# Expert rows written back to their tokens by indirect writes; a separate order of work for each stretch of slots

## The chip, the cores and the metric

One Trainium2 chip, one of its cores, float32 throughout. The metric is the device time of one execution in microseconds. The kernel before took 1560.17 us, the median of 3 runs (1556.99 to 1563.42).

## The reference, cut to what matters

x is (2, 2048, 128). After a layer norm, xn goes two ways. One is a gated delta rule of 8 heads (state 128x128 per head and batch), then Wo, a residual, a layer norm and an MLP (128 to 512 to 128, exact GELU). The other is a mixture of 32 experts: sigmoid scores, the best 4 of 8 groups, the best 6 experts in them, weights normalised and times 2.5, plus a shared expert.

```python
def expert_step(acc, inp):
    gu, dn, c = inp
    g = xf @ gu[:I].T
    u = xf @ gu[I:].T
    o = jax.nn.silu(g) * u @ dn.T
    return (acc + c[:, None] * o, None)
...
xn = _layernorm(x, axis=-1)
s = _L0_attn_ref(xn, ...)
g = _silu(_L0_ffn_ref(xn, ...))
x = x + s * g
```

## The kernel before, in words

**Slots.** The 4096 tokens are 32 tiles of 128 (the two batches alternate); a tile has two halves of four heads, so there are 64 groups. The kernel is one software pipeline over slots: slot s starts group s and, at fixed lags, works on earlier ones. In slot s the delta rule projects q, k and v (`project_q`, L749), takes SiLU on ScalarE, squares, sums them on VectorE (`sums`, L1663), makes inverse norms on GpSimd (`norms`, L1996 to L2000), scales on VectorE (`hats`), transposes and multiplies on TensorE (`turn_k`, `turn_q`, `products`) and masks the products with the decays (`products` of VectorE, L1688), which frees the two PSUM banks `psA` for slot s+1. `scale_k` on GpSimd (L2006) makes `kdec` from k and a norm. `causal` on GpSimd (L2012) masks the decays, `exp_D` on ScalarE (L1236) takes their exponentials after loading its table (L1128).

**Block inverse.** Every second slot, the diagonal 16x16 blocks of a tile's two groups go through DRAM to other partitions (`blocks_to_partitions`, L502 and L505 on SP), 30 dependent steps on VectorE invert them (`block_rows`, L1649 and L1653), and they come back (`inverses_in_place`, L511 and L518). Three slots after its own (LAGB) a group goes on from there: `first_P` (L799), `first_T`, `second_P`, `second_T`, `last_P`, `last_W`, with `first_Q`, `first_TW`, `second_TW` (L1710 is a copy in it) on VectorE. The recurrence (`rec_KS`, `rec_R`, `rec_U`, `rec_out`, `rec_dS`, `rec_S`) follows at LAGC = 4, the MLP (`fin_x1` to `fin_s`; `fin_rsqrt` on GpSimd, `fin_h0` L1765) at LAGF = 6, its result going to DRAM as `s_scratch`.

**Stretches of slots.** Slots 0 to 7 also normalise the input in chunks and route: VectorE chooses experts and counts them (`groups_scored` to `placed`), so that each (token, choice) has a row in `xs_scratch`, sorted by expert and padded to 128 rows per expert tile (224 tiles, zeroed at the start by 14 DMAs). In slots 7 to 21 GpSimd scatters xn there, 192 indirect DMAs of 128 rows (`scatter`, L1962), 13 a slot, while the shared expert runs. In slots 24 to 51 the experts run, two batches of four tiles a slot: `load_rows` and `load_experts` (SP), `moe_T`, `moe_G` (L903), `moe_hT`, `moe_Y` on TensorE through one PSUM bank, copies and SiLU on ScalarE, `moe_h` (L1741) on VectorE; `moe_y` leaves the result in `ey`, which `store_batch` (SP) stores to `ys_scratch`. From slot 54 on, two tiles a slot are finished: `gather` on GpSimd (L1972) fetches the six expert rows of each of 128 tokens in 6 indirect DMAs, `load_again` (SP) fetches x, `s_scratch` and the shared expert's rows, and VectorE adds them up by `mixing` (6 steps, L1791), then `gate_silu` and `fin_out` (L1778, L1782), then the store.

**Order.** Every engine takes its instructions in the order in which they are written. Each has one loop over all slots with an order for even and one for odd slots; the functions of a stretch stand in it behind a test of the slot. GpSimd's is

```python
for s in range(NSLOTS):
    if s % 2 == 0:
        ...
        norms(s)
        ...
        causal(s); causal(s + 1)
        for i in scattered_at(s, 0): scatter(i)
        for t in finals_at(s + 1)[0:1]: gather(t)
        for t in finals_at(s + 1)[1:2]: gather(t)
        scale_k(s)
```

Constants: 64 groups, SCAT0 = 7, MOE0 = 24, MOEN = 28, `fslot(t)` = max(54 + t/2, 2t + 8).

## Time and profile before

| | |
|---|---|
| runs, median (lowest to highest) | 1560.17 us (1556.99 to 1563.42) |
| profiled execution | 1556.32 us |
| its span, first to last instruction | 1554.5 us |
| TensorE (PE), weight loads (PEld) busy | 1323.6 us (85%), 1135.4 us (73%) |
| VectorE (DVE), ScalarE (ACT), GpSimd (POOL) busy | 1103.9 us (71%), 789.7 us (51%), 703.6 us (45%) |
| mean granted clock of TensorE | 0.933 |

A row of groups names the line, engine, operation and tiles, the number of instructions, then their busy time in all and the mean of one in ns, then the idle time of the engine just before them and what ended it. Shares over the whole span mix stretches with different limits, so the rows below are cut by stretch. SPq is the queue of DMA issues of SyncE (SP). The span of an indirect DMA on POOL is the time in which its descriptors are made, not that of the transfer.

### The profile page before, as it was taken

Reading aid. Unit: us, or ns where it says so; the run is one execution under the profiler, and the core shown is the slowest. Engines: PE = TensorE matmul, PEld = TensorE weight load, DVE = VectorE, ACT = ScalarE, POOL = GpSimd, SP = SyncE. Lnnn points to the kernel's source line nnn. Section 1 sums busy time; section 2 is a strip of 40 time slices with the busy share of each in tenths; the row PEclk is TensorE's granted clock in tenths of the full one; section 3 lists DMA queues with packets and bytes.
Section 4 is the critical chain, followed back from the end, with each engine's and each line's share of the span. In section 5 each row is a group of like instructions: output and inputs, shape, how many; then the busy total and the mean of one; then the engine's idle time right before and its main releaser. Section 6 shows DMA issues by size and latency. Waiting matters only on the chain.

```text
span 1554.5 us, 33261 instructions
## 1 busy us (share of the span) xinstructions
PE 1323.6 (85%) x11285; PEld 1135.4 (73%) x11286; DVE 1103.9 (71%) x3134; ACT 789.7 (51%) x1606; POOL 703.6 (45%) x832
## 2 busy tenths in 40 slices
PE   3685578888888889999999999999999987878772
PEld 2564467777777778888888888888888776667662
DVE  4469887877667667666666666666666778988864
ACT  2563245544455555555666666655566545455231
POOL 2421128788778851212212212122211477777766
PEclk8677889999999999999999999999999999999885
DMA  5931103323322324554545445455453243444333
GB/s 160 390 101 44 36 18 91 77 75 81 86 67 84 86 57 116 147 144 129 131 129 149 134 124 136 128 146 143 130 130 99 63 95 88 97 102 99 82 86 84
DMA packets 281945, 169.65 MB, mean 109 GB/s; under 512 B 126321, under 2 KB 256818, under 8 KB 279858
## 3 DMA queue, kind: packets, MB, share of 16 engines
q1 hardware_dynamic: 267474, 127.66, 32.7%
q0 software_dynamic: 12288, 25.19, 5.6%
q10 hardware_dynamic: 2016, 14.68, 2.3%
q8 instruction: 91, 1.49, 0.4%
q14 instruction: 76, 0.62, 0.1%
HBM read 110.54 MB, written 56.89 MB: 108 GB/s over the span
## 4 chain that ended last, share of the span: by engine, by line
PE 40%; POOL 19%; DVE 18%; issue 9%; DMA 4%; SPq 3%; ACT 1%; POOLq 0%; DVEq 0%; ACTq 0%
POOL xs_scratch L1962 10%; PE psA L749 5%; POOL region L1972 3%; PE psM L903 3%; DVE blkT L1653 3%; DVE blkP L1649 3%; PE psM L915 3%; PE psB L806 3%; PE psB L799 2%; POOL rn L1998 2%; SPq L518 2%; PE psC L866 2%; PE psC L876 2%; PE psC L877 2%; PE psA L789 2%
## 5 line engine op out<-in xcount | busy, mean ns | idle before, releaser
L749 PE MATMUL psA<-wqkv_sb,nT 128*128 128x512 f32 x384 | 204.0, 635 | 24.5 <-DVE MA L1688 23.0
L1962 POOL DMA_INDIRECT xs_scratch<-xn,row x192 | 191.7, 998 | 58.5 <-issue 55.6
L1972 POOL DMA_INDIRECT region<-ys_scratch,row x192 | 186.9, 974 | 57.5 <-issue 54.4
L2006 POOL TENSOR_TENSOR kdec<-qk,rn 128x512 f32<-128x512 f32 x64 | 68.1, 1065 | 287.3 <-PE psC L885 286.6
L1698 DVE TENSOR_TENSOR Qm<-psB,level 128x512 f32<-128x512 f32 x64 | 44.1, 689 | 111.8 <-PE psB L799 111.6
L1263 ACT ACTIVATE U<-psC 128x512 f32<-128x512 f32 x64 | 38.2, 597 | 165.5 <-PE psC L866 165.5
L1653 DVE TENSOR_TENSOR blkT<-blkT,blkP 64x15 f32<-64x15 f32 (+7 forms) x480 | 106.0, 221 | 16.5
L1649 DVE TENSOR_TENSOR blkP<-blkM,blkT 64x15 f32<-64x15 f32 (+7 forms) x480 | 105.7, 220 | 15.3
L769 PE MATMUL psA<-ident,hat 128*128 128x128 f32 x512 | 84.4, 291 | 31.7 <-DVE hat L1668 30.2
L1998 POOL TENSOR_TENSOR rn<-rn,nhalf 128x8 f32<-128x8 f32 x64 | 107.1, 1674 | 5.3
L789 PE MATMUL psA<-kT 128*128 128x128 f32 x512 | 106.7, 291 | 1.8 <-ACT qT L1244 1.8
L876 PE MATMUL psC<-qgT,S 128*128 128x128 f32 x512 | 106.6, 292 | 1.1 <-ACT U L1263 1.0
L1996 POOL TENSOR_SCALAR rn<-ssq 128x8 f32<-128x8 f32 x64 | 15.4, 241 | 203.2 <-DVE ssq L1663 199.2
L749 PEld LDWEIGHTS psA<-wqkv_sb,nT 128*128 128x128 f32 x384 | 64.7, 197 | 58.4 <-issue 26.3
L877 PE MATMUL psC<-MA,U 128*128 128x128 f32 x512 | 105.0, 289 | 0.0
L799 PEld LDWEIGHTS psB<-base,MA 128*128 128x128 f32 x512 | 67.7, 199 | 49.9 <-DMA base<-inverted_scratch 32.3
L1663 DVE TENSOR_REDUCE ssq<-hat 128x8 f32<-128x1024 f32 x64 | 77.8, 1215 | 36.8 <-ACT hat L1214 36.8
L790 PE MATMUL psA<-qT,kT 128*128 128x128 f32 x512 | 101.6, 281 | 0.0
L806 PE MATMUL psB<-Qm,base 128*128 128x128 f32 x512 | 76.5, 296 | 22.4 <-DVE Qm L1698 22.4
L1723 DVE SCALAR_TENSOR_TENSOR R<-psC,dec,v 128x128 f32<-128x128 f32 x256 | 71.6, 342 | 30.6 <-PE psC L855 30.6
L1688 DVE TENSOR_TENSOR MA<-psA,decay 128x512 f32<-128x512 f32 x128 | 84.5, 684 | 10.5 <-ACT decay L1236 6.5
L799 PE MATMUL psB<-base,MA 128*128 128x128 f32 x512 | 72.9, 288 | 21.7 <-DMA base<-inverted_scratch 20.2
(226 smaller groups left out, 3482.6 us busy)
## 6 DMA issues: line engine op xcount, KB each, us to landing
region<-in_wd SPq DMA_DIRECT2D x224, 128.0 KB, 2.4
decay<-C_scratch SPq DMA_DIRECT2D x64, 256.0 KB, 4.3
Eb<-E_scratch SPq DMA_DIRECT2D x64, 256.0 KB, 3.9
xs_scratch<-S ACTq DMA_DIRECT2D x14, 1024.0 KB, 13.2
region<-xs_scratch SPq DMA_DIRECT2D x56, 256.0 KB, 3.7
ys_scratch<-region SPq DMA_DIRECT2D x56, 256.0 KB, 3.5
blocks_scratch<-MA SPq DMA_DIRECT2D x256, 8.0 KB
inverted_scratch<-blkT SPq DMA_DIRECT2D x64, 64.0 KB
```

Of the source, the lines that this page charges most:

```text
L749: return nc.tensor.matmul(psA[bank][:], nT[:, tile(s) % 4, :], wqkv_sb[:, what, half * W4:(half + 1) * W4], start=True, stop=True)
L789: nc.tensor.matmul(psA[part][:, j * 2 * P:j * 2 * P + P], kT[:, r, c], kT[:, r, c], start=True, stop=True)
L790: last = nc.tensor.matmul(psA[part][:, j * 2 * P + P:(j + 1) * 2 * P], kT[:, r, c], qT[:, c], start=True, stop=True)
L799: last = nc.tensor.matmul(psB[0][:, h * P:(h + 1) * P], MA[:, s % 4, h, 0, :], base[:, 0, s % 2, h, :], start=True, stop=True)
L806: last = nc.tensor.matmul(psB[1][:, c], base[:, 1, s % 2, h, :], Qm[:, c], start=True, stop=True)
L876: nc.tensor.matmul(psC[0][:, c], S[:, tile(s) % B, hh, :], qgT[:, r, c], start=True, stop=False)
L877: last = nc.tensor.matmul(psC[0][:, c], U[:, c], MA[:, r, h, 1, :], start=False, stop=True)
L1649: step(nc.vector.tensor_tensor(blkP[:, 0:rest, 0:left], blkM[:, j, left:BASE].unsqueeze(2).to_broadcast([NQ, rest, left]), blkT[:, 0, j, 0 ...
L1653: step(nc.vector.tensor_tensor(blkT[:, 0, left:BASE, 0:left], blkT[:, 0, left:BASE, 0:left], blkP[:, 0:rest, 0:left], ALU.subtract), 2 * j ...
L1962: nc.gpsimd.indirect_dma_start(xs_dram, bass.IndirectOffsetOnAxis(row[:, t, k:k + 1], 0), xn[:, t, :], None).then_inc(scattered, 16)
L1972: nc.gpsimd.indirect_dma_start(gath[:, t % 4, k, :], None, ys_dram, bass.IndirectOffsetOnAxis(row[:, t, k:k + 1], 0)).then_inc(gathered[t ...
L1998: nc.gpsimd.tensor_tensor(rn[:, 0, :], rn[:, 1, :], nhalf[:], ALU.pow).then_inc(norms_ready, 1)
```

## The change

**Back to the tokens.** Each row of xn grows by 12 numbers (WIDE = 140): the six rows that the token was given, and for each of them where it is to go, its home (token times 6 plus choice, in a table `c_home` from the host, less an offset). `scatter` writes the whole 560 bytes. When a batch is loaded, `place` on VectorE compares the six rows that came along with the row that it is, which tells the choice, and makes `home`, the row of `back_scratch` to write to (padding rows go to a part behind). `scatter_back` on GpSimd writes `ey` there, four indirect DMAs of 128 rows for each batch, 224 in all. `store_batch`, `gather` and `ys_scratch` are gone; `load_again` fetches the six rows of all 128 tokens as one plain DMA of 393 KB, 3 KB per partition. `moe_y` waits for the writes of the batch two before, instead of for its store.

**Other edits.** `scale_k` moves from GpSimd to ScalarE (four multiplications of 128x128). The scatters are 12 a slot in slots 7 to 22. Zeroing takes 16 DMAs. `rec_S` waits for `OT_done` too. `exp_D`, `gate_exps` and `decay_exps` each ask for the table. `groups_chosen` and `experts_chosen` are cut in pieces. 

**Order.** Each engine's loop is replaced by five stretches (slots 0 to 7, 8 to 23, 24 to 51, 52 to 63, and the rest written out), each with its own order, in which the work of up to four neighbouring slots is interleaved; what enters and leaves a stretch is written out between them. The diff shows that for GpSimd, and TensorE's and SP's orders in part; the other engines' are of the same kind.

```diff
+WIDE = P + 2 * 6
-    PER = max(1, -(-SCATS // 15))
+    PER = max(1, -(-SCATS // 16))
+    ROUTED = SCAT0 + 1
-        xn = sb("xn", [P, TILES, P])
+        xn = sb("xn", [P, TILES, WIDE])
-        ys_dram = dram("ys_scratch", (SLOTS * P, P))
+        back_dram = dram("back_scratch", (ROWS + SLOTS * P, P))
-        ZR = 2048
+        ZR = 1792 if SLOTS * P % 1792 == 0 else P
...
@@ SP
             def load_rows(q):
...
                     sp.wait_ge(xs_turned, nth(q - 2))
+                    sp.wait_ge(home_ready, nth(q - 2))
-            def store_batch(q):
...
             def load_again(t):
...
+                sp.dma_start(gath[:, t % 4, 0:TOPK, :], back_dram[t * P * TOPK:(t + 1) * P * TOPK, :].rearrange("(p k) d -> p k d", k=TOPK)).then_inc(again_in[t % 4], 16)
...
+            for s in range(MOE0 + MOEN, GROUPS):
+                if s % 2 == 0:
+                    if s >= MOE0 + MOEN + 3:
+                        for f in finals_at(s - 3 + 1):
+                            load_again(f)
...
+                    if s >= MOE0 + MOEN + 2:
+                        blocks_to_partitions(tile(s - 2 - 2))
...
+                    if s >= MOE0 + MOEN + 2:
+                        inverses_in_place(tile(s - 2 - 2))
...
@@ PE
+            for s in range(MOE0, MOE0 + MOEN):
+                if s % 2 == 0:
+                    if s >= MOE0 + 1:
+                        moe_G(second_batch(s - 1))
+                    if s >= MOE0 + 1:
+                        products(s - 1, 1)
+                    project_q(s)
...
+                    project_k(s)
+                    if s >= MOE0 + 1:
+                        moe_Y(second_batch(s - 1))
+                    fin_x1(tile(s - LAGF))
+                    first_P(s - LAGB)
+                    moe_T(first_batch(s))
...
+                    turn_q(s)
...
@@ ACT
+            def scale_k(s):
+                act.wait_ge(norms_ready, nth(s, 3, 3))
+                if alive(s - 4):
+                    act.wait_ge(dS_done, nth(s - 4))
+                for h in range(HALF):
+                    c = slice(h * P, (h + 1) * P)
+                    last = nc.scalar.mul(kdec[:, s % 4, c], qk[:, s % 2, 1, c], rn[:, 2, (s % 2) * HALF + h:(s % 2) * HALF + h + 1])
+                last.then_inc(kdec_ready, 1)
             def exp_D(t, half):
-                if half == 0:
-                    use_exp_and_ln()
...
+                use_exp_and_ln()
...
             def moe_y(q):
...
-                    act.wait_ge(ys_out[q % 2], nth(q // 2 - 1, 16, 16))
+                    act.wait_ge(back_out[q % 2], nth(q // 2 - 1, 16 * MB, 16 * MB))
@@ DVE
+                        nc.vector.tensor_scalar(xn[:, :, P:P + TOPK], posk[:, :, 0:TOPK], 1.0, None, ALU.subtract).then_inc(rows_ready, 1)
...
+                        nc.vector.tensor_tensor(xn[:, :, P + TOPK:WIDE], xn[:, :, P + TOPK:WIDE], xn[:, :, P:P + TOPK], ALU.subtract).then_inc(rows_ready, 1)
...
             def rec_S(s):
...
+                dve.wait_ge(OT_done, nth(s))
...
+            def place(q):
+                dve.wait_ge(xs_in[q % 2], nth(q // 2, 16, 16))
+                if q >= 2:
+                    dve.wait_ge(back_out[q % 2], nth(q // 2 - 1, 16 * MB, 16 * MB))
+                nc.vector.scalar_tensor_tensor(found[:], xs[:, q % 2, :, P:P + TOPK], float(-q * MB * P), along(own[:, 0:MB], TOPK),
+                                               ALU.add, ALU.is_equal).then_inc(found_ready, 1)
+                dve.wait_ge(found_ready, nth(q, 1, 3))
+                nc.vector.tensor_tensor(found[:], found[:], xs[:, q % 2, :, P + TOPK:WIDE], ALU.mult).then_inc(found_ready, 1)
+                dve.wait_ge(found_ready, nth(q, 2, 3))
+                nc.vector.tensor_reduce(taken[:], found[:], AX_X, ALU.add).then_inc(found_ready, 1)
+                dve.wait_ge(found_ready, nth(q, 3, 3))
+                nc.vector.scalar_tensor_tensor(home[:, q % 2, :], taken[:], float(ROWS + q * MB * P), own[:], ALU.add, ALU.add).then_inc(home_ready, 1)
...
@@ POOL
-            def gather(t):
...
-                for k in range(TOPK):
-                    nc.gpsimd.indirect_dma_start(gath[:, t % 4, k, :], None, ys_dram, bass.IndirectOffsetOnAxis(row[:, t, k:k + 1], 0)).then_inc(gathered[t % 4], 16)
+            def scatter_back(q):
+                pool.wait_ge(home_ready, nth(q))
+                pool.wait_ge(ey_ready, nth(q))
+                for j in range(MB):
+                    nc.gpsimd.indirect_dma_start(back_dram, bass.IndirectOffsetOnAxis(home[:, q % 2, j:j + 1], 0), ey[:, q % 2, j, :], None).then_inc(back_out[q % 2], 16)
...
-            def scale_k(s):
...
-            for s in range(NSLOTS):
...
+            for s in range(ROUTED, MOE0):
+                if s % 2 == 0:
+                    if s >= ROUTED + 2:
+                        norms(s - 2)
+                    if s >= ROUTED + 2:
+                        fin_rsqrt(tile(s - 2 - LAGF))
+                    if s >= ROUTED + 2:
+                        for i in scattered_at(s - 2, 0):
+                            scatter(i)
...
+            for s in range(MOE0, MOE0 + MOEN):
+                if s % 2 == 0:
+                    if s >= MOE0 + 3:
+                        scatter_back(second_batch(s - 3))
+                    if s >= MOE0 + 2:
+                        norms(s - 2)
+                    if s >= MOE0 + 2:
+                        fin_rsqrt(tile(s - 2 - LAGF))
+                    if s >= MOE0 + 2:
+                        causal(s - 2)
+                    if s >= MOE0 + 2:
+                        scatter_back(first_batch(s - 2))
+                else:
+                    if s >= MOE0 + 3:
+                        scatter_back(second_batch(s - 3))
+                    if s >= MOE0 + 3:
+                        causal(s - 3 + 1)
+                    if s >= MOE0 + 2:
+                        norms(s - 2)
+                    if s >= MOE0 + 3:
+                        fin_bias(tile(s - 3 - LAGF))
+                    if s >= MOE0 + 2:
+                        scatter_back(first_batch(s - 2))
```

## Rows read from the trace of the kernel before

**Rows 1.** windows: PE, PEld, DVE, ACT, POOL busy; clock, DMA, GB/s

```profile
0.00:240.70 240.70, 150.93 (x1004) 122.10 (x1006) 167.74 (x520) 101.04 (x203) 62.54 (x79) 0.80 0.39 124
240.70:597.30 356.60, 309.71 (x2602) 263.05 (x2602) 255.27 (x666) 173.41 (x352) 264.80 (x290) 0.95 0.32 80
597.30:1203.40 606.10, 600.72 (x5441) 524.85 (x5441) 407.12 (x1135) 370.21 (x756) 125.46 (x184) 1.00 0.50 133
1203.40:1459.50 256.10, 212.55 (x1826) 179.93 (x1824) 214.29 (x618) 121.68 (x246) 187.22 (x208) 0.95 0.38 89
1459.50:1554.60 95.10, 49.69 (x419) 45.45 (x419) 59.52 (x197) 23.37 (x50) 63.54 (x72) 0.73 0.33 85
```

**Rows 2.** windows, line 1663 alone: DVE busy (x slots), clock, DMA, GB/s

```profile
225.50:240.60 15.10, 1.21 (x1) 1.00 0.24 75
240.60:552.70 312.10, 16.95 (x14) 0.95 0.32 80
552.70:597.20 44.50, 2.44 (x2) 0.96 0.34 81
```

**Rows 3.** groups of POOL, 230.0 to 564.5 us (busy, mean ns | idle before)

```profile
L1962 POOL DMA_INDIRECT xs_scratch<-xn,row x192 | 191.7, 998 | 58.5 <-issue 55.6 <-POOL rn L2000 2.3 <-DVE ssq L1663 0.6
L1998 POOL TENSOR_TENSOR rn<-rn,nhalf 128x8 f32<-128x8 f32 x15 | 25.1, 1676 | 1.2
L2000 POOL TENSOR_TENSOR rn<-rn,dec 128x4 f32<-128x4 f32 x15 | 9.6, 640 | 1.2
L2006 POOL TENSOR_TENSOR kdec<-qk,rn 128x512 f32<-128x512 f32 x15 | 15.7, 1049 | 0.4
```

**Rows 4.** timeline of POOL: the first and the last scatters (start us, us)

```profile
230.23 1.34 POOL L1962 DMA_INDIRECT xs_scratch<-xn,row  x1 [0.30 <-POOL rn L2000]
563.17 1.09 POOL L1962 DMA_INDIRECT xs_scratch<-xn,row  x1 [0.18 <-issue]
```

**Rows 5.** groups of PE, expert stretch

```profile
L903 PE MATMUL psM<-region 128*128 128x128 f32 x448 | 63.6, 285 | 3.4 <-ACT region L1273 3.3
```

**Rows 6.** groups of POOL, last nine slots of the finals

```profile
L1972 POOL DMA_INDIRECT region<-ys_scratch,row x107 | 105.2, 983 | 32.1 <-issue 29.9 <-POOL rn L2000 1.5 <-DVE region L1791 0.6
```

**Rows 7.** groups of DVE, same nine slots

```profile
L1791 DVE SCALAR_TENSOR_TENSOR region<-region,share 128x128 f32<-128x128 f32 x108 | 37.2, 351 | 3.2
L1653 DVE TENSOR_TENSOR blkT<-blkT,blkP 64x15 f32<-64x15 f32 (+7 forms) x60 | 14.5, 242 | 2.1
L1710 DVE COPY Tm<-psB 32x128 f32<-32x128 f32 x9 | 2.6, 284 | 7.4 <-PE psB L824 4.4 <-issue 2.9
```

**Rows 8.** timeline of the run-out

```profile
1453.66 3.65 SPq L502 DMA_DIRECT2D blocks_scratch<-MA  x8
1480.99 1.22 PE L799 MATMUL psB<-base,MA 128*128 128x128 f32 x4 [6.80 <-DMA base<-inverted_scratch]
1531.34 0.41 DVE L1765 TENSOR_SCALAR h<-x,fmv,frstd 128x128 f32<-128x128 f32 x1 [5.60 <-POOL frstd L1979]
1545.43 0.95 POOL L1972 DMA_INDIRECT region<-ys_scratch,row  x1 [0.30 <-issue]
1548.00 1.13 DVE L1791 SCALAR_TENSOR_TENSOR region<-region,share 128x128 f32<-128x128 f32 x3 [3.89 <-DMA region<-ys_scratch,row]
```

**Rows 9.** operations on xs_scratch

```profile
DMA to landing us min/median/max: 2.9/3.8/17.4
```

**Rows 10.** groups of ACT, last nine slots of the finals

```profile
L1320 ACT ACTIVATE region<-region 128x128 f32<-128x128 f32 x20 | 5.8, 306 | 11.1 <-DVE region L1778 11.0
```

**Rows 11.** groups of ACT, expert stretch

```profile
L1128 ACT ACT_TABLE_LOAD x14 | 18.0, 1283 | 0.2
```

**Rows 12.** groups of DVE, expert stretch

```profile
L1653 DVE TENSOR_TENSOR blkT<-blkT,blkP 64x28 f32<-64x28 f32 (+7 forms) x210 | 43.7, 208 | 7.2
```

**Rows 13.** groups of POOL, expert stretch

```profile
L2000 POOL TENSOR_TENSOR rn<-rn,dec 128x4 f32<-128x4 f32 x28 | 5.6, 202 | 2.2
```

**Rows 14.** page part 6, DMA issues (KB each, us to landing)

```profile
region<-xs_scratch SPq DMA_DIRECT2D x56, 256.0 KB, 3.7
```

More of the change, by code:

```diff
@@ L402, in build @@
         s_out = [sem(f"s_out{k}") for k in range(2)]
-        gathered = [sem(f"gathered{k}") for k in range(4)]
         again_in = [sem(f"again_in{k}") for k in range(4)]
@@ L1448, in _ @@
+            for t in finals_at(GROUPS + 6 - 1):
+                gate_silu(t)
+            for t in finals_at(GROUPS + 7 - 1):
+                gate_silu(t)
         @block.vector
@@ new lines, in _ @@
+            products(ROUTED - 3, 0)
+            products(ROUTED - 3, 1)
+            running()
+            fin_norm(tile(ROUTED - 2 - LAGF))
+            second_TW(ROUTED - 3 - LAGB)
+            sums(ROUTED - 2)
+            rec_S(ROUTED - 3 - LAGC)
+            decayed_q(ROUTED - 3)
+            hats(ROUTED - 2)
+            block_rows(tile(ROUTED - 2 - 2), range(0, 2))
+            first_Q(ROUTED - 2 - LAGB)
+            fin_h0(tile(ROUTED - 2 - LAGF))
+            block_rows(tile(ROUTED - 2 - 2), range(2, 5))
```

1863 lines of the change are left out of this document (1343 added, 520 removed).

## The prediction

> **What bounds the kernel now.** I read it by stages, because each has another limit. A slot (one of 64 groups of four heads) passes `sums` (L1663) once on VectorE, so its 64 reductions date the slots; cutting the span at slots 8, 24, 52 and 64 gives five stretches: start and router (240.7 us), scattering (356.6), experts (606.1), finals (256.1) and the run-out (95.1). [rows 1] show the busy time of every engine in each; [rows 2] count the reductions: 22.3 us a slot while rows are scattered, and in one slot with nothing in its way 15.1 us. I take that 15.1 us as the ring that no order can cut: project, SiLU, squares, `sums`, `norms` on GpSimd, `hats`, transposes, products, and free PSUM for the next slot.
>
> Scattering is bound by GpSimd. From the first indirect write to the end of the last pass 334.0 us [rows 4]. The 192 writes take 191.7 us, and 58.5 us go idle just before them, 0.30 us each: 1.30 us a write, 250.2 us [rows 3]. The rest of GpSimd's queue fills the other 84 us almost wholly, 15.7 us of it `scale_k` (`kdec`).
>
> The experts are bound by TensorE: 600.7 of 606.1 us busy at a granted clock of 1.00 (2.4 GHz) [rows 1], and even its most delayed group of products lost only 3.4 us in 28 slots [rows 5]. GpSimd is busy for 125.5 us there, VectorE for 407.1, ScalarE for 370.2.
>
> The finals are bound by two engines at once. GpSimd gathers six rows for each tile, 12 gathers a slot: 105.2 us and 32.1 idle before them in the last nine slots [rows 6]. VectorE is busy for 214.3 of 256.1 us, and mixing alone takes 37.2 us of those nine slots [rows 7]. So without the gathers VectorE is next, at 17.9 us a slot (214.3/12) plus waits between dependent steps.
>
> The run-out is a chain of latencies in which GpSimd still has gathers: the last normalisation waits 5.60 us for GpSimd, and the last mixing 3.89 us for the gather issued at 1545.43 [rows 8].
>
> **The change, part by part.**
> *Start and router.* The router's steps on VectorE are cut up and put between those of the slots. They are the same steps plus two more in `placed`, some 0.6 us by what its row conversion and a small product cost; VectorE is busy for 167.7 of 240.7 us, so little can be won: -4 us, between -15 and +10.
>
> *Scattering.* 13 writes a slot become 12, over 16 slots; they are still 192, of 560 bytes rather than 512. I price them as now. Bounds: nothing, or 9% more of 191.7 us (17 us) if the cost went with bytes; the mean of a 512-byte gather, 983 ns [rows 6], is nearly that of a 512-byte write, 998, so the count of rows seems to set it. `scale_k` leaves for ScalarE: 15.7 us and 0.4 idle. 334.0 - 16.1 = 317.9 us from first to last write, so the last ends near 548. Slots 22 and 23 now take 44.5 us [rows 2], though only a few writes are left; with an order of their own, `norms` of slot 23 (some 2.5 us, of which 1.68 and 0.64 stand in [rows 3]) and the rest of one ring (some 13 us) put `sums` of slot 24 at about 564 instead of 597.3: -33. GpSimd will not be kept that full in every slot; I take -26, between -33 and -8 (half of `scale_k`).
>
> *Experts.* The 56 stores of `ey` by SP are gone; 224 indirect writes come to GpSimd, eight a slot: 8 x 1.30 = 10.4 us, less 1.05 for `scale_k`. With 125.5/28 = 4.5 us now, GpSimd has 13.9 us of work in a slot of 21.65. Its order counts more: in every slot the four writes of the batch before stand ahead of `norms`, 5.2 us for which `hats`, the transposes and the next projection wait behind it. The slot is 21.65 - 15.1 = 6.5 us longer than the ring, so 5.2 us fit, with 1.3 to spare. A write lands a median 3.8 us after issue [rows 9]; `moe_y` waits for the writes of two batches earlier, some 20 us before: hidden. ScalarE gets four multiplications a slot (nearest: 128x128 from SBUF, 306 ns [rows 10], 1.2 us), and splitting `exp_D` adds two table loads per pair of slots at 1283 ns [rows 11]: 13.2 + 1.2 + 1.3 = 15.7 us of 21.65. VectorE gets `place`, eight small steps a slot; I price each as a block step, 208 ns and 34 idle [rows 12]: 1.9 us, 16.4 in all. All of it lies under TensorE, whose work is the same. I add 4 us for order; between -10 and +26. The +26: beside indirect writes and `hats` the small product of `norms` takes 640 ns [rows 3] rather than 202 [rows 13], 0.44 us a slot; block steps take 242 ns [rows 7] rather than 208 [rows 12], 0.5 us a slot over both kinds; (0.44 + 0.5) x 28 = 26 us if all of it reached TensorE. I take none of it, since both have slack.
>
> The Trainium skill has a rule that speaks against this move (SBUF — State Buffer, section Who interferes with whom): a VectorE instruction with two SBUF inputs contends with a GpSimd instruction that reads SBUF. The 640 against 202 ns agrees with it; by the rule the whole 26 us would be in reach, and the sum would be 1531 instead of 1505, inside my forecast's own range, so it is no rival by itself.
>
> *Finals.* 192 gathers become 32 plain loads of 393 KB on SP's queue, ahead of mixing; 256 KB from `xs_scratch` land in 3.7 us [rows 14], so I put some 5 us on one, issued about a slot early: hidden. VectorE then sets the pace. It idles 41.8 of 256.1 us; what goes is the part that follows from GpSimd's queue. Six tiles' worth of dependent steps remain idle whatever happens (7.4 us before one copy alone [rows 7]), so I take 1.3 us a slot: -16, between 0 and -25.
>
> *Run-out.* The last normalisation loses its wait behind gathers (5.6 less 1.3 of own work: -4.3), the last mixing some 3 of its 3.89 us [rows 8], earlier tiles as much again in part: -12, between -28 and +4. From the blocks of the last tile at 1453.66 [rows 8] to the end the chain of block inverse, recurrence and last MLP stays.
>
> *Without price:* `rec_S` also waits for the outputs now, which TensorE makes next to its input (hidden by the four slots until that state is read); 16 zero stores instead of 14, long before the first scatter.
>
> **Sum:** -4 - 26 + 4 - 16 - 12 = -54. The profiled execution took 1556.3 us, 1.8 more than its span; 1502 by that. The median shown is 3.9 above it, so I predict 1505.
>
> **Rivals.**
> *Slower: the writes ahead of `norms` starve TensorE in the experts.* Where: each of 28 slots, GpSimd. It decides from 6.5 us between `sums` and the start of `norms`; I have 5.2, and a write at 1.65 us or 1.5 us of lateness elsewhere reaches it. Each further us costs 28. To undo my gain it needs 2.1 us a slot beyond that; 3 us (two writes late, 2.6, and 0.44 of the contention above) would cost 85: 1505 - 4 + 85 = 1586. For: the experts are the one stretch with no slack on TensorE. Against: GpSimd still has 7.8 us of idle time in the slot, and `sums` itself comes some us after the batch that the writes wait for.
>
> *The bound only moves.* SP's loads stand in one queue with the block shuttle (blocks out, back, inverses out, back), which took 27.3 us from the first issue at 1453.66 to `first_P` at 1480.99 [rows 8]. In the finals it has about a slot and a half, 32 us; two loads of 5 us ahead of it make 37, and the finals keep their length. Scattering gains the 16 us of `scale_k` alone, the run-out nothing: -16 + 4 = -12, about 1548.
>
> *Everything packs:* scattering -33, finals -25, run-out -22, start -10, experts -5: -95, about 1465. For it speaks that four stretches had to share one order. The Trainium skill would go further in the experts (Trainium Kernel Development and Optimization, section Performance Expectations: weight-load share, not matmul busy time, tells how near the limit is); weight loads are busy 524.9 of 606.1 us, so by it up to 81 us would be open there. The idle times of [rows 5] show almost no gap to fill, and I keep -5.
>
> **How the numbers follow.** Forecast 0.50, everything packs 0.20, bound only moves 0.18, slower 0.12. The forecast alone would be 1480 to 1530; with three quarters of the packed case and most of the moved one, the range is 1460 to 1550. About 0.5% (8 us) is what a measurement here tells from no change. Faster: 0.50 + 0.20 + 0.13 of the moved case = 0.83; same: the rest of it and a little of the slower one, 0.07; slower: 0.10.
>
> **What would show it.** Right: no `region<-ys_scratch`; `sums` 20 to 21 us apart in scattering with GpSimd full; 28 expert slots still in 600 to 615 us with TensorE over 97% busy; `norms` starting right behind the fourth write; finals with VectorE over 88% busy and GpSimd below half. Wrong: TensorE idle in the experts behind `hats` (slower rival), or in the finals behind `base<-inverted_scratch` (moved bound); scatter writes over 1.1 us; expert slots clearly below 21 us, which would say that busy time misled me.

## The result, and the profile after

The kernel after took 1541.91 us (median of ten runs, 1537.65 to 1551.88), the kernel before 1561.15 us (median of ten): a ratio of 0.988 with a 95% interval of 0.9857 to 0.9903, 15 to 22 us faster. I had said 1505 us, 55 us faster. The direction was right, the gain about a third of the forecast.

The profiled execution took 1536.33 us with a span of 1534.5. I cut both traces where `sums` of slots 8, 24, 52 and 63 begins (slot 64 has no `sums`, so finals and run-out are now parted at slot 63, and I set their two terms against the measurement both singly and together). In us:

| stretch | before | after | difference | forecast |
|---|---|---|---|---|
| start and router, to slot 8 | 240.7 | 251.4 | +10.7 | -4 |
| scattering, slots 8 to 23 | 356.6 | 327.8 | -28.8 | -26 |
| experts, slots 24 to 51 | 606.1 | 629.6 | +23.5 | +4 |
| finals, slots 52 to 62 | 236.9 | 230.4 | -6.5 | -16 |
| slot 63 and run-out | 114.2 | 95.3 | -18.9 | -12 |
| sum | 1554.5 | 1534.5 | -20.0 | -54 |

These are the windows of the experts and of the finals in the kernel after, in the form of [rows 1] (start:end, length, then busy time of PE, PEld, DVE, ACT and POOL, the granted clock, the DMA share and GB/s):

```profile
579.20:1208.80 629.60, 597.99 (x5436) 526.09 (x5436) 433.59 (x1356) 438.82 (x896) 330.73 (x379) 0.99 0.49 130
1208.80:1439.20 230.40, 190.93 (x1664) 157.82 (x1662) 196.08 (x579) 133.71 (x281) 40.38 (x65) 0.98 0.33 87
```

and the finals of the kernel before at the new cut:

```profile
1203.40:1440.30 236.90, 196.34 (x1674) 164.74 (x1672) 199.07 (x581) 116.90 (x234) 171.93 (x192) 0.95 0.39 90
```

The reader should see two things. In the experts GpSimd has gone from 125.5 to 330.7 us and TensorE, with the same work, is busy for 598.0 of 629.6 us where it was busy for 600.7 of 606.1: some 26 us are idle that were not. In the finals GpSimd has fallen from 171.9 to 40.4 us, and VectorE is busy for 196.1 of 230.4 us, nearly what it was, 199.1 of 236.9.

TensorE's idle time in the experts has three places. The groups of TensorE in slots 24 to 51 of the kernel after (busy, mean ns | idle before, and what ended it), beside [rows 5], where no group had lost over 3.4 us:

```profile
L920 PE MATMUL psA<-ident,hat 128*128 128x128 f32 x224 | 36.9, 289 | 11.3 <-DVE hat L2261 11.3
L952 PE MATMUL psB<-base,MA 128*128 128x128 f32 x224 | 30.8, 281 | 9.0 <-DMA base<-inverted_scratch 9.0
L1116 PE MATMUL psL<-ident,h 128*128 128x128 f32 x14 | 4.7, 333 | 10.2 <-DVE h L2370 10.2
```

Where two of the three come from is seen in one even slot, 28. First GpSimd, then VectorE, then TensorE, in the timeline of the kernel after:

```profile
666.51 0.96 POOL L2818 DMA_INDIRECT back_scratch<-region,home  x1 [3.90 <-ACT region L1646]
...
670.30 0.96 POOL L2818 DMA_INDIRECT back_scratch<-region,home  x1 [0.30 <-issue]
671.33 0.24 POOL L2842 TENSOR_SCALAR rn<-ssq 128x8 f32<-128x8 f32 x1
671.65 1.68 POOL L2844 TENSOR_TENSOR rn<-rn,nhalf 128x8 f32<-128x8 f32 x1
673.41 0.71 POOL L2848 TENSOR_TENSOR rn<-rn,dec 128x4 f32<-128x4 f32 x1
674.08 0.67 POOL L2823 TENSOR_SCALAR frstd<-fmv 128x1 f32<-128x1 f32 x1
674.83 0.58 POOL L2825 TENSOR_TENSOR frstd<-frstd,nhalf 128x1 f32<-128x1 f32 x1
...
668.13 1.21 DVE L2254 TENSOR_REDUCE ssq<-hat 128x8 f32<-128x1024 f32 x1
...
673.36 0.69 DVE L2259 TENSOR_TENSOR hat<-qk,rn 128x512 f32<-128x512 f32 x1 [1.11 <-POOL rn L2844]
673.97 0.68 DVE L2261 TENSOR_TENSOR hat<-qk,rn 128x512 f32<-128x512 f32 x1
675.45 0.65 DVE L2370 TENSOR_SCALAR h<-x,fmv,frstd 128x128 f32<-128x128 f32 x1 [0.79 <-POOL frstd L2825]
...
674.71 0.66 PE L920 MATMUL psA<-ident,hat 128*128 128x128 f32 x4 [0.77 <-DVE hat L2261]
676.15 0.33 PE L1116 MATMUL psL<-ident,h 128*128 128x128 f32 x1 [0.78 <-DVE h L2370]
```

`sums` ends at 669.34, but GpSimd is still issuing the four writes of the batch before, the first of which waited until 666.51 for ScalarE's copy of `ey`. `norms` starts at 671.33, two us behind the end of `sums`. `hats` (L2259) waits for its second step (L2844), `turn_q` (L920) for `hats`; `fin_rsqrt` (L2823, L2825) stands behind `norms`, so `h` (L2370) waits too, and `fin_T` (L1116) for `h`: 0.77 + 0.78 us that TensorE has nothing to do, once in each pair of slots.

### The profile page after: what moved, and what is told of

It is laid out like the page before. It is cut to its first block, busy times and chain, and to the rows that moved or that the text cites. A ratio compares the mean times of both kernels' runs of the same rounds, so it can differ in the third digit from the quotient of the medians.

```text
span 1534.5 us, 34054 instructions
## 1 busy us (share of the span) xinstructions
PE 1315.8 (86%) x11285; PEld 1124.9 (73%) x11286; DVE 1118.8 (73%) x3360; ACT 923.3 (60%) x1911; POOL 678.1 (44%) x800
## 4 chain that ended last, share of the span: by engine, by line
PE 31%; DVE 13%; POOL 11%; issue 9%; SPq 7%; DMA 5%; ACT 5%; POOLq 0%; DVEq 0%; ACTq 0%
PE psA L900 4%; POOL back_scratch L2818 3%; POOL xs_scratch L2812 3%; SPq L525 3%; POOL rn L2844 2%; PE psC L1031 2%; PE psA L920 2%; DVE blkT L2244 2%; PE psC L1032 2%; DVE blkP L2240 2%; PE psA L940 2%; DMA inverted_scratch<-blkT 2%; PE psC L1040 2%; PE psA L941 2%; PE psB L952 2%
## 5 line engine op out<-in xcount | busy, mean ns | idle before, releaser
L2818 POOL DMA_INDIRECT back_scratch<-region,home x224 | 218.8, 977 | 289.1 <-ACT region L1646 119.0
L2812 POOL DMA_INDIRECT xs_scratch<-xn,row x192 | 193.2, 1006 | 63.3 <-issue 56.8
L920 PE MATMUL psA<-ident,hat 128*128 128x128 f32 x512 | 87.0, 301 | 44.5 <-DVE hat L2261 27.3
L2244 DVE TENSOR_TENSOR blkT<-blkT,blkP 64x15 f32<-64x15 f32 (+7 forms) x480 | 99.1, 206 | 16.5
L2844 POOL TENSOR_TENSOR rn<-rn,nhalf 128x8 f32<-128x8 f32 x64 | 107.8, 1684 | 5.3
L2240 DVE TENSOR_TENSOR blkP<-blkM,blkT 64x15 f32<-64x15 f32 (+7 forms) x480 | 98.0, 204 | 14.5
L920 PEld LDWEIGHTS psA<-ident,hat 128*128 128x128 f32 x512 | 64.0, 153 | 51.3 <-DVE hat L2261 29.8
L952 PE MATMUL psB<-base,MA 128*128 128x128 f32 x512 | 73.4, 288 | 26.5 <-DMA base<-inverted_scratch 20.4
L952 PEld LDWEIGHTS psB<-base,MA 128*128 128x128 f32 x512 | 65.0, 198 | 40.2 <-issue 24.4
L1585 ACT ACTIVATE kdec<-qk,rn 128x128 f32<-128x128 f32 x256 | 81.4, 391 | 15.4 <-issue 8.8
L940 PEld LDWEIGHTS psA<-kT 128*128 128x128 f32 x512 | 78.1, 193 | 17.0 <-ACT kT L1577 9.6
L959 PE MATMUL psB<-Qm,base 128*128 128x128 f32 x512 | 75.4, 294 | 16.1 <-DVE Qm L2289 15.5
```

The source lines that it names most:

```text
L920: last = nc.tensor.transpose(psA[bank][:, h * P:(h + 1) * P], hat[:, which, h * P:(h + 1) * P], ident[:])
L940: nc.tensor.matmul(psA[part][:, j * 2 * P:j * 2 * P + P], kT[:, r, c], kT[:, r, c], start=True, stop=True)
L952: last = nc.tensor.matmul(psB[0][:, h * P:(h + 1) * P], MA[:, s % 4, h, 0, :], base[:, 0, s % 2, h, :], start=True, stop=True)
L2240: step(nc.vector.tensor_tensor(blkP[:, 0:rest, 0:left], blkM[:, j, left:BASE].unsqueeze(2).to_broadcast([NQ, rest, left]), blkT[:, 0, j, 0 ...
L2244: step(nc.vector.tensor_tensor(blkT[:, 0, left:BASE, 0:left], blkT[:, 0, left:BASE, 0:left], blkP[:, 0:rest, 0:left], ALU.subtract), 2 * j ...
L2812: nc.gpsimd.indirect_dma_start(xs_dram, bass.IndirectOffsetOnAxis(row[:, t, k:k + 1], 0), xn[:, t, :], None).then_inc(scattered, 16)
```

## The experiments

All but one start from the kernel after; ratios are to the kernel before, with their 95% intervals, and stretch lengths are from the traces, cut as above. One trace is one execution. old_finals has the same instructions as the kernel after up to slot 52, and its first three stretches took 251.8, 324.5 and 628.9 us instead of 251.4, 327.8 and 629.6. Nine traces with the new order of scattering and `scale_k` on ScalarE span 322.3 to 327.8 us there, so the kernel after is the longest of them, and the ten with the new order of the run-out span 93.2 to 100.3 us. Differences of a few us in one stretch show little.

**norms_first: `norms` ahead of the writes.** In GpSimd's order for even expert slots:

```diff
-                    if s >= MOE0 + 3:
-                        scatter_back(second_batch(s - 3))
                     if s >= MOE0 + 2:
                         norms(s - 2)
                     if s >= MOE0 + 2:
                         fin_rsqrt(tile(s - 2 - LAGF))
+                    if s >= MOE0 + 3:
+                        scatter_back(second_batch(s - 3))
```

> The kernel after, with `norms` and `fin_rsqrt` ahead of the four writes of the second batch in GpSimd's order for even expert slots. Theory 1 (in every even expert slot the writes end 2 us after `sums`, so that `hats`, `turn_q` and `h` come late by 1.55 us in all): TensorE's waits before `turn_q` and for `h` in slots 24 to 51 fall from 11.3 + 10.2 us to under 4 together, the stretch from 629.6 us to 606 to 612, the span by 17 to 23 us. Rival A (VectorE and GpSimd slow each other beside the writes, and only the waits trade places): the waits come back before other products, the stretch stays at 620 or more. Rival B (the write, now later, holds up `ey` or `home`): ScalarE waits before `moe_y`, and the stretch stays at 620 or more.

Measured: 1513.08 us, 0.9718 (0.9693 to 0.9744). The window of the experts:

```profile
577.10:1182.80 605.70, 590.46 (x5438) 521.45 (x5437) 437.15 (x1357) 439.16 (x896) 329.96 (x379) 1.00 0.49 135
```

and the groups of TensorE in it that waited before:

```profile
L920 PE MATMUL psA<-ident,hat 128*128 128x128 f32 x224 | 35.6, 282 | 1.1 <-DVE hat L2261 1.1
L952 PE MATMUL psB<-base,MA 128*128 128x128 f32 x224 | 30.8, 281 | 9.6 <-DMA base<-inverted_scratch 9.6
L1116 PE MATMUL psL<-ident,h 128*128 128x128 f32 x14 | 4.1, 295 | 0.8 <-DVE h L2370 0.8
```

The waits for `hat` and `h` went from 21.5 us to 1.9, the stretch from 629.6 to 605.7 us, what it was before the change. Theory 1 holds for the waits and for the stretch, which neither rival allowed. Whether the 1.55 us are lateness alone this run doesn't show: with the new order GpSimd's small steps are also done before VectorE starts `hats`, beside which they run in the kernel after. That is taken up further down. The wait for the block inverses (L952) stayed, 9.6 us where it was 1.4 us before the change. The stretch is as long as before all the same, because TensorE's matmuls now take 590.5 us instead of 600.7; why they do is open.

**zero_early: the second half of the zero stores back in slot 1.** In ScalarE's order of slots 0 to 7:

```diff
-                    if s >= 3 and 0 <= s - 3 < 2:
-                        zero_rows(s - 3, 2)
...
-                    if s >= 2 and 0 <= s - 2 < 2:
-                        zero_rows(s - 2, 2)
+                    if s == 2:
+                        zero_rows(0, 2)
...
                     if s >= 1:
                         squares(s - 1)
+                    if s == 2:
+                        zero_rows(1, 2)
```

> The kernel after, with the second half of the zero stores issued behind `squares` of slot 1 (as in the kernel before) instead of behind `squares` of slot 2. Theory 1 (the start grew because these eight stores were moved by a slot: ScalarE issues them for 9.8 us from 78.0 us, and they hold the DMA engines until about 105 us, while the first block inverses wait to land): `sums` of slot 8 starts at about 241 us instead of 251.4, TensorE's 9.3 us of waiting at the first `base<-inverted_scratch` fall below 3, the span shortens by 8 to 12 us. Rival (the router's steps, cut up and put between those of the slots, make the start longer by themselves): slot 8 stays at 248 to 252 us and the span changes by less than 3 us.

Measured: 1532.75 us, 0.983 (0.9802 to 0.9859), so 0.5% below the ratio of the kernel after, at the edge of its interval. The trace does not show the gain where theory 1 puts it. ScalarE's DMA issues (ACTq) and its next instruction behind them, in the kernel after:

```profile
40.39 8.48 ACTq L1511 DMA_DIRECT2D xs_scratch<-S  x8
48.91 0.60 ACT L1571 ACTIVATE v<-psA 128x512 f32<-128x512 f32 x1 [7.49 <-issue]
...
78.00 9.80 ACTq L1511 DMA_DIRECT2D xs_scratch<-S  x8
87.85 1.28 ACT L1585 ACTIVATE kdec<-qk,rn 128x128 f32<-128x128 f32 x4 [8.81 <-issue]
```

and the later issue in this one:

```profile
61.57 9.53 ACTq L1511 DMA_DIRECT2D xs_scratch<-S  x8
```

The stores moved as meant, yet slot 8 starts at 253.2 us. Now slot 2 is late (its `sums` at 92.3 instead of 79.1 us) and slot 4 starts when it did (146.4 and 146.2). TensorE's 9.3 us of waiting at the first inverses are gone, as theory 1 said, but its wait for ScalarE's part of the input normalisation (L841 behind L1486) rose from 23.0 to 31.9 us over the start, and ScalarE issues the stores: the wait moved. Theory 1 fails for the length of the start. The profiled run was the slowest of the four. In three_edits below, with the same move and an execution below that run's own median, slot 8 starts at 251.6 us, so no trace shows a gain there; where the 0.5% come from, if they are more than noise, is open.

**old_start: slots 0 to 7 in the order of before**, on all five engines, everything else as after; the order is written out call by call, so the diff is only shown in its kind (VectorE):

```diff
-            for s in range(0, ROUTED):
-                if s % 2 == 0:
...
+            sums(6)
...
+            placed(0)
+            placed(1)
```

> The kernel after, with the order of the kernel before for slots 0 to 7 on all five engines (the router's steps in one piece again; `scale_k` stays on ScalarE, behind `silu_v` of the next slot; 16 zero stores of 560-byte rows stay). Theory 1 (the first stretch grew by its new order: steps of the router between those of the slots): `sums` of slot 8 starts at 239 to 244 us instead of 251.4, the stretches behind keep their lengths, the span falls by 8 to 12 us. Rival (the first stretch grew by what the change added to it: `scale_k` on ScalarE, more table loads, two more zero stores, longer rows): slot 8 stays at 248 to 254 us and the span within 3 us.

Measured: 1531.99 us, 0.9828 (0.9806 to 0.9851). Slot 8 starts at 247.3 us, between the two theories, slot 24 at 569.6 instead of 579.2. I read the first write as what decides, since GpSimd's queue is nearly full in the stretch that it opens. GpSimd's timeline of the kernel after, and VectorE's step that it waits for:

```profile
233.12 0.20 POOL L2848 TENSOR_TENSOR rn<-rn,dec 128x4 f32<-128x4 f32 x1
239.49 1.20 POOL L2812 DMA_INDIRECT xs_scratch<-xn,row  x1 [6.17 <-DVE xn L2211]
...
238.82 0.36 DVE L2211 TENSOR_TENSOR xn<-xn 128x192 f32<-128x192 f32 x1
```

and of old_start:

```profile
234.00 1.44 POOL L2775 DMA_INDIRECT xs_scratch<-xn,row  x1 [0.18 <-issue]
```

`placed` fills the rows and homes last (L2211) and ends 5.9 us after GpSimd is free. With the old order GpSimd doesn't wait for it: 234.0 us, against 239.49 and 230.23 [rows 4]. So 5.5 of the 9.3 us are the order's by this trace. Two more runs below have the same first slots, and their first writes are at 231.01 (old_start_norms) and 235.50 (place_later), so it is 4 to 8.5 us. I put the rest down to what the change added; no run parts that.

**old_scale_k: `scale_k` back on GpSimd in slots 8 to 23.**

```diff
@@ POOL
+                    if s >= ROUTED + 2:
+                        scale_k(s - 2)
@@ ACT
-                    if s >= ROUTED + 2:
-                        scale_k(s - 2)
```

> The kernel after, with `scale_k` back on GpSimd in slots 8 to 23 alone (16 x 1.05 us). Theory 1 (scattering is bound by GpSimd's work, as forecast): the stretch grows from 327.8 us by 14 to 18 us, and 192 writes stay at about 1.0 us each. Rival (its own order, and not the 16 us of work, shortened the stretch; GpSimd has room): it grows by less than 6 us.

**old_scattering: slots 8 to 23 in the order of before**, on all five engines, with 12 writes a slot and `scale_k` on ScalarE behind `silu_v` of the next slot (a place that I chose); the diff is of the kind of old_start.

> The kernel after, with the order of the kernel before for slots 8 to 23 on all five engines (12 writes a slot, `scale_k` on ScalarE behind `silu_v` of the next slot). Theory 1 (GpSimd's work sets the time from first to last write, and the new order only lets slot 24 follow sooner): first to last write stays at 317 to 323 us, from the end of the last write to `sums` of slot 24 it takes 30 to 35 us instead of 20.0, the stretch grows from 327.8 us to 338 to 344. Rival (the new order is what keeps GpSimd supplied): first to last write grows to 328 us or more, the stretch to 345 or more.

Measured: old_scale_k 1549.48 us, 0.9939 (0.9919 to 0.9959), the stretch 333.8 us, 6.0 longer; old_scattering 1559.75 us, 0.9998 (0.9981 to 1.0016), the stretch 343.0 us, 15.2 longer. Neither theory of either run is right alone. GpSimd's groups between first and last write, of the kernel after:

```profile
L2812 POOL DMA_INDIRECT xs_scratch<-xn,row x192 | 193.2, 1006 | 63.3 <-issue 56.8 <-DVE xn L2211 6.2 <-DMA decay<-C_scratch 0.3
L2842 POOL TENSOR_SCALAR rn<-ssq 128x8 f32<-128x8 f32 x15 | 3.9, 257 | 7.4 <-DVE ssq L2254 6.5 <-POOL dec L2837 0.2
```

of old_scale_k:

```profile
L2806 POOL DMA_INDIRECT xs_scratch<-xn,row x192 | 191.4, 997 | 63.3 <-issue 56.0 <-DVE xn L2205 6.2 <-DMA decay<-C_scratch 0.8
L2860 POOL TENSOR_TENSOR kdec<-qk,rn 128x512 f32<-128x512 f32 x15 | 15.7, 1046 | 0.2
L2836 POOL TENSOR_SCALAR rn<-ssq 128x8 f32<-128x8 f32 x15 | 3.8, 256 | 2.7 <-DVE ssq L2248 1.3 <-POOL dec L2831 0.2
```

and of old_scattering:

```profile
L3575 POOL DMA_INDIRECT xs_scratch<-xn,row x192 | 194.4, 1013 | 64.3 <-issue 58.1 <-DVE xn L2765 6.2
L3605 POOL TENSOR_SCALAR rn<-ssq 128x8 f32<-128x8 f32 x16 | 3.9, 242 | 23.3 <-DVE ssq L2808 22.4 <-POOL dec L3600 0.2
```

A write costs the same everywhere, 997 to 1013 ns. From the first to the end of the last it takes 319.7 us after (334.0 before), 328.1 with `scale_k` back and 341.8 with the old order. So the 15.7 us of `scale_k` bring 8.4 (up to 11 against the other traces of the new order, 316.8 to 319.4): without it GpSimd waits 6.5 us for `sums` where it waited 1.3. And under the old order taking it away brings nothing: GpSimd waits 22.4 us for `sums`. In these runs both parts were needed, less work on GpSimd and an order that has `sums` ready. Where `scale_k` stands on ScalarE under the old order may be part of it; no other place was run. From the last write to `sums` of slot 24 it takes 20.0 us after and 33.1 before, but 10.4 in old_scattering, where GpSimd had already been waiting for the slots. On time old_scattering can't be told from the kernel before. Its experts took 638.7 us, 9 more than after; why is open.

**plain_loads: the kernel before with plain loads for its gathers.**

```diff
@@ SP, load_again
+                sp.dma_start(gath[:, t % 4, 0:TOPK, :], ys_dram[t * P * TOPK:(t + 1) * P * TOPK, :].rearrange("(p k) d -> p k d", k=TOPK)).then_inc(again_in[t % 4], 16)
@@ POOL
-                    for t in finals_at(s + 1)[0:1]:
-                        gather(t)
```

> The kernel before, with the 192 gathers of the finals replaced by 32 plain loads of 393 KB on SP's queue (rows of `ys_scratch` in their order, so the sums over choices take the wrong rows); every order of work stays as in the kernel before. Theory 1 (the gathers' place in GpSimd's queue, with the order of before, is most of what the finals and the run-out gained): from slot 52 to the end 351 us become 322 to 335, most of it behind slot 63. Rival A (VectorE's own order and work set the finals; the new order made the gain): at most 8 us go. Rival B (the loads on SP's queue hold up the blocks' way through DRAM): TensorE waits longer at `base<-inverted_scratch`, and nothing goes.

**old_finals: slot 52 to the end in the order of before**, on all five engines, everything else as after; the diff is of the kind of old_start.

> The kernel after, with the order of the kernel before from slot 52 to the end on all five engines (plain loads, no gathers, `scale_k` on ScalarE). Theory 1 (VectorE's work sets the slots of the finals whatever the order; the order written out for the run-out made the part of its gain that the loads alone did not): slots 52 to 62 stay within 3 us of 230.4, from `sums` of slot 63 to the end it takes 106 to 110 us instead of 95.3, the span grows by 10 to 15 us. Rival (the run-out's gain has another source, such as GpSimd without `scale_k`): from slot 63 on it takes 95 to 100 us, and the span stays within 4 us.

Measured (plain_loads loads the wrong rows, but as many bytes as the kernel after): plain_loads 1546.24 us, 0.991 (0.9887 to 0.9934); old_finals 1547.71 us, 0.9934 (0.9917 to 0.9951). The windows of the last two stretches of plain_loads:

```profile
1204.60:1434.60 230.00, 193.23 (x1678) 160.86 (x1678) 199.16 (x580) 117.66 (x234) 58.28 (x74) 0.97 0.35 90
1434.60:1542.90 108.30, 65.48 (x570) 59.48 (x568) 74.47 (x235) 28.15 (x62) 7.90 (x13) 0.79 0.34 94
```

and of old_finals:

```profile
1205.30:1434.30 229.00, 193.41 (x1662) 160.45 (x1660) 197.94 (x580) 134.97 (x279) 45.96 (x65) 0.96 0.34 89
1434.30:1543.00 108.70, 65.14 (x571) 59.79 (x571) 74.36 (x235) 30.59 (x70) 5.91 (x12) 0.78 0.34 94
```

The two agree, though one has the kernel before in front and the other the kernel after: 230.0 and 229.0 us for the finals, 108.3 and 108.7 for the run-out. So the loads alone made all of the finals' gain (6.9 us) and 6 of the run-out's. The order added nothing to the finals, and 13 us to the run-out by the trace of the kernel after, 8 to 15 by the ten traces with its run-out. VectorE has 196 to 199 us of work in the finals whatever the order. In the run-out one wait shows the order's part: in old_finals TensorE waits for the last inverses as it did before (6.80 us, [rows 8]),

```profile
1472.78 2.07 PE L979 MATMUL psB<-base,MA 128*128 128x128 f32 x8 [6.23 <-DMA base<-inverted_scratch]
```

and after it does not. Rival B of plain_loads, the loads in the way of the inverses, is not seen: TensorE's waits for them in the finals were 7.8 us before and are 6.9 us in plain_loads.

**one_table: one request for the exponential's table** from slot 52 on.

```diff
             def exp_D(t, half):
-                use_exp_and_ln()
+                if half == 0 or t < (MOE0 + MOEN) // 2:
+                    use_exp_and_ln()
```

> The kernel after, with the second half's request for the exponential's table left out from slot 52 on, where only copies and a scaling lie between the two halves. Theory 1 (finals are bound by VectorE's 211 us of work in 246.5 us, with its own order): the load goes (6 x 1.28 us on ScalarE), TensorE's 8.1 us of waiting for `gel` shrink, but slots 52 to 63 shorten by at most 3 us. Rival (ScalarE's table loads between `exp_D` and `silu_k` delay the next `sums` in every odd slot): slots 52 to 63 shorten by 5 to 8 us.

Measured: 1538.44 us, 0.9872 (0.9844 to 0.9901); slots 52 to 62 took 227.2 us, 3.2 less. But norms_first and zero_early, without this edit, had 228.2 and 229.8, so at most 1 to 3 us are the edit's: theory 1, and on the whole time it can't be told from none. The later runs agree: 227.0 to 227.6 us in the four traces with the edit, 228.2 to 230.5 in those without it.

**three_edits: norms_first, zero_early and one_table together.**

> The kernel after with the three edits of this call together. If each works where it is and none covers another, the span falls by 10 + 20 + 3 = 33 us, from 1534.5 to about 1501, and the time to about 1508 us. If the stretches hand their gain on to a common bound (GpSimd's writes in scattering, or the block inverses' way through DRAM), it falls by less than 20.

Measured: 1508.98 us, 0.9688 (0.9661 to 0.9715), span 1507.0, 27.5 below. The experts gave 23.5 of it (606.2 us), scattering 3.4, the finals 2.8; the start none (251.6), and the run-out is 1.9 longer. No edit touches scattering, whose 324.4 us are among those of the other traces. The expected sum fell short by what zero_early was to bring.

**old_start_norms: old_start, norms_first and one_table together.**

> The kernel after with the order of before for slots 0 to 7, `norms` ahead of the writes in even expert slots, and one table request from slot 52 on. If the first stretch's loss is one of order: 240 + 326 + 606 + 229 + 98 = 1499 us of span, against 1507.0 with the three edits of the call before. If not: 1506 to 1510.

Measured: 1504.08 us, 0.965 (0.9624 to 0.9677), span 1498.5: 244.3 + 323.3 + 605.2 + 227.1 + 98.7. This is the lowest median here, 38 us below the kernel after; its interval overlaps that of three_edits. The sum came out, its first term did not: 244.3 us, not 240.

**place_later: `place` behind the block steps**, on top of old_start_norms, in VectorE's order for the experts:

```diff
                 else:
-                    place(first_batch(s - 1))
                     block_rows(tile(s - 1 - 2), range(5, 7))
...
                         block_rows(tile(s - 2 - 2), range(10, BASE - 1))
+                    if s >= MOE0 + 2:
+                        place(first_batch(s - 2))
```

> The kernel of `old_start_norms`, with one `place` per pair of slots moved from ahead of the block steps 5 to 9 to behind the last block step. Theory 1 (the inverses come back late for TensorE because `place` stands among the steps of the block inverse): they leave VectorE 0.9 us earlier, TensorE's 10.4 us of waiting for `base<-inverted_scratch` in slots 24 to 51 fall to 2 to 5 us, the stretch from 605.2 to 597 to 601 us. Rival (TensorE is full, so that a wait taken away comes back elsewhere, or the way through DRAM sets it): the stretch stays at 603 to 608 us.

Measured: 1609.97 us, 1.0321 (1.0294 to 1.0349), and the experts took 714.4 us, 109 more. Both theories are wrong by far. The end of the block steps and the last step of `place` on VectorE, then SP's queue, in the timeline:

```profile
739.85 0.37 DVE L2234 COPY blkT<-blkT 64x256 f32<-64x256 f32 x1
...
740.78 0.16 DVE L2333 SCALAR_TENSOR_TENSOR home<-taken,own 128x4 int32<-128x4 f32 x1
...
741.01 0.38 SPq L541 DMA_DIRECT2D region<-xs_scratch  x1
...
746.38 1.30 SPq L518 DMA_DIRECT2D inverted_scratch<-blkT  x2
```

and the groups of TensorE that wait longest in the experts, with the step of `place` that waits on VectorE:

```profile
L952 PE MATMUL psB<-base,MA 128*128 128x128 f32 x224 | 43.8, 358 | 66.9 <-DMA base<-inverted_scratch 66.9
L1021 PE MATMUL psC<-R,Wt 128*128 128x128 f32 x224 | 31.4, 284 | 17.0 <-DVE R L2301 17.0
L2326 DVE SCALAR_TENSOR_TENSOR found<-region,own 128x24 f32<-128x24 f32 x56 | 10.0, 178 | 41.5 <-DMA back_scratch<-region,home 41.0
```

`load_rows` (L541) waits for `home` of two batches earlier, because `place` reads the rows that it overwrites, and on SP's queue it stands ahead of `load_experts` and of `inverses_in_place` (L518). The block steps end at 740.22, `home` at 740.94; `load_rows` goes at 741.01, and the inverses leave at 746.38, 6.2 us after they were ready. In old_start_norms the same `place` had ended 6.1 us before the block steps. Moving 0.8 us of VectorE's work by some 6 us thus set the whole queue behind it. The 109 us are made up of three parts: TensorE waits 66.9 us for the inverses instead of 10.4; it waits 17.0 us for `rec_R`, which stands on VectorE behind a `place` that now waits for the writes to `back_scratch` to land; and the same matmuls take 624.5 us instead of 589.1, with a granted clock in this stretch of 0.93 instead of 1.00. That SP's queue is behind the first part is read from the trace and the order of the queue; no run parted SP's wait from the others.

## Why the prediction was wrong

The span fell by 20 us instead of 54. Of the 34 us between them the experts make 19.5, the start 14.7 and the finals 9.5; scattering and the run-out gave 2.8 and 6.9 more than forecast. The sum itself has a slip of one: 1502 and 3.9 are 1506, not 1505.

*Start: wrong.* The failing step was "They are the same steps plus two more in `placed`", with little to win or lose. Their order counted: the router's steps stand among those of the slots, `placed` ends later, and GpSimd's writes start 9.3 us late, 4 to 8.5 of them by the order. I priced steps by their durations and not by the time at which the last of them is done. The zero stores, which I put under "without price", weren't the cause either, as far as the traces of zero_early and three_edits show.

*Scattering: right in sum, not in its parts.* -28.8 against -26. The write span came out at 319.7 us against 317.9, but not by the 16.1 us that I subtracted: `scale_k` accounts for 8.4, and the order for the rest. "GpSimd will not be kept that full in every slot" was the right reserve.

*Experts: the step that failed most.* "The slot is 21.65 - 15.1 = 6.5 us longer than the ring, so 5.2 us fit, with 1.3 to spare." Both numbers were off. Of the 5.2 us only 2.0 lie behind the end of `sums`; the rest pass before it. But the 6.5 us aren't there. They are what the slot has over the ring; what decides is when the engines behind `norms`, which take their work in order, ask for it. In norms_first `turn_q` starts 5.75 us after `sums` of slot 28 starts. `norms` start 1.76 us later in the kernel after than in norms_first (3.20 against 1.44 us behind the start of `sums`), and `turn_q` comes 0.84 us later: 0.9 us of spare, not 6.5. "`norms` starting right behind the fourth write" was on my list of signs of being right; it came, and it was the loss.

The change's own orders also ask sooner than those of before did. In the kernel before TensorE asked for `turn_k` first, 7.30 us after `sums` of slot 28, and for `turn_q` at 10.91:

```profile
690.99 0.66 PE L769 MATMUL psA<-ident,hat 128*128 128x128 f32 x4
694.60 0.60 PE L769 MATMUL psA<-ident,hat 128*128 128x128 f32 x4
```

`norms` started 2.71 us behind `sums` there, only 0.5 us sooner than in the kernel after, and neither VectorE nor TensorE waited for it. In the kernel after `turn_q` stands ahead of `turn_k` in even slots, and VectorE can start `hats` 4.05 us behind `sums` (norms_first) instead of 6.46. No run has the writes ahead of `norms` with the old orders of VectorE and TensorE, so what each part took isn't shown; that `norms` in time is enough, norms_first shows.

So the slower rival had the right place and the wrong threshold; its price was 21.5 us of waiting (1.55 for each pair of slots) instead of 85.

A second term failed there: the 26 us of slower small steps, of which "I take none of it, since both have slack". In the kernel after `hats` starts just as GpSimd goes on to its small product (L2848) and to `fin_rsqrt` (L2823), which take 0.71 and 0.67 us. In norms_first, slot 28, the two are done before `hats` starts:

```profile
665.16 0.24 POOL L2842 TENSOR_SCALAR rn<-ssq 128x8 f32<-128x8 f32 x1 [6.94 <-DVE ssq L2254]
667.24 0.20 POOL L2848 TENSOR_TENSOR rn<-rn,dec 128x4 f32<-128x4 f32 x1
667.40 0.23 POOL L2823 TENSOR_SCALAR frstd<-fmv 128x1 f32<-128x1 f32 x1
...
667.77 0.67 DVE L2259 TENSOR_TENSOR hat<-qk,rn 128x512 f32<-128x512 f32 x1
...
669.47 0.65 PE L920 MATMUL psA<-ident,hat 128*128 128x128 f32 x4
```

From the start of L2848 to that of L2825 it takes 1.42 us after and 0.47 in norms_first. The 0.95 us between them are more than the 0.79 us for which `h` waits. So by estimate the 10.2 us that TensorE waited for `h` are the slower steps' and the 11.3 us for `hat` the lateness'; norms_first took both away at once, and no run parts them. The length of the product has two values in the experts: 20 of 28 took 702 to 706 ns in the kernel after and 8 took 198 to 200, in norms_first 9 and 19 (703 to 706, and 198 to 201), and in the kernel before all took 201 to 203. Every long one ran beside `hats`. Their means are 560 and 361 ns against 202 [rows 13].

The Trainium skill has it that a VectorE instruction with two SBUF inputs contends with a GpSimd instruction that reads SBUF (SBUF — State Buffer, section Who interferes with whom). The trace agrees: `hats` has two inputs, and the steps beside it took 0.7 us instead of 0.2. My upper bound of +26 held the result by luck: it was the price of slower small steps in every slot, and the 23.5 us came from waits in every second one, by estimate half of them lateness.

The Trainium skill names the weight loads' busy share, beside MFU, as the measure of how near the limit is (Trainium Kernel Development and Optimization, section Performance Expectations). By that share 81 us (606.1 less 524.9, [rows 1]) would have been open in the experts; of the runs here none took the stretch below 605.2 us.

`place` was priced at 1.9 us "under TensorE" a slot, which holds where it stands. I did not name who waits for it: SP's `load_rows`, and with it the queue. place_later puts a price on that: 109 us for 6 us of lateness in each pair of slots.

"A write lands a median 3.8 us after issue [rows 9]" was a misreading: that row is of the zero stores and the loads, and no trace here has the landing of an indirect write. What I drew from it held: of ScalarE's 16.7 us of idle time before `moe_y` in the experts 16.3 are for TensorE, none for a write.

*Finals and run-out: right together, wrong apart.* -25.4 against -28. In the finals I took VectorE's idle time to follow from GpSimd's queue; 6.9 us did. In the run-out the loads gave 6 of the 12 us forecast, and the order 13 more (8 to 15), which I had as nothing because "the chain of block inverse, recurrence and last MLP stays": it stays, but it can be started and interleaved better. That the two misses nearly cancel is luck.

"The bound only moves" did not come about: with the loads of 393 KB on SP's queue the run-out shortened in every run. "Everything packs" (-95) was not reached by any run. The order of before in the start, `norms` first and one table request give 1498.5 us of span together, 56 us below the kernel before, which is the forecast's size by other parts: +3.6, -33.3, -0.9, -9.8 and -15.5.

## What to carry to other kernels

Slack on an in-order engine is not the length of a slot less that of its ring: it is the time until that engine's queue asks for the result, and 1.8 us of lateness met 0.9 us of it where I had counted 6.5. A new order of the engines behind can take that time away: here TensorE asked for `turn_q` 5 us sooner than before. For each wait that a change adds, follow the queue of the engine that waits, not only the engine that is waited for: 0.8 us of work done 6 us later on VectorE cost 109 us, a good half of it, as the trace reads, in waits for transfers behind it in SP's queue. An order of its own for each stretch should be tried stretch by stretch: here it was worth 15 to 21 us in scattering and 8 to 15 in the run-out, nothing in the finals, and it cost 3 to 10 us at the start and, by one place in GpSimd's order, 24 in the experts.

## What the runs showed of the hardware

An indirect write of 128 rows took GpSimd 1006 ns with rows of 560 bytes and 998 with 512 [rows 3]: 9% more bytes made it 0.8% longer. Other counts of rows were not run. Writes of 512-byte rows to `back_scratch` took 977 ns in the kernel after and 1009 in norms_first. A DMA store issued by ScalarE isn't free for it: eight of 980 KB each took 8.48 and 9.80 us of its queue in the kernel after, and the instruction behind them stood for 7.49 and 8.81 us. GpSimd's product of 128x4 has two lengths, 0.20 us and, beside VectorE's `hats`, 0.70 us.
